# Cross-attention and scan layer: order of the first batch's normalisation, keys, values and loads

## The edit

- VectorE normalises context 0 directly after its own statistics, and takes the statistics of x 0 afterwards.
- ScalarE moves both halves of the transposed context 0 and signals the first; VectorE no longer moves the second. The first keys run in the order (0,0), (1,0), (0,1), (1,1) of output half and input half, and wait for the second input half only before the third product.
- Keys 0 go to unit 2, values 0 to unit 1, and neither waits for a bank. Both leave `singles`. TensorE waits for values 0 to be read before the first scores.
- Queries signal each of their two halves, and scores wait for theirs.
- On the load queue, the key weights go ahead of x 0, and context 1 ahead of the value weights.
- The identity products are 11 and 2 where they were 13 and 3, and write to unit 1.

```diff
-        singles = [("context", 0), ("keys", 0), ("x", 0), ("values", 0), ("context", 1), ("queries", 0), ("x", 1), ("keys", 1),
+        singles = [("context", 0), ("x", 0), ("context", 1), ("queries", 0), ("x", 1), ("keys", 1),
...
         def bank_of(what, n):
-            return bank[bank_number(what, n)]
+
+            return unit[1][:, 2:4] if (what, n) == ("values", 0) else bank[bank_number(what, n)]
+
+        def keys_place(b, g):
+
+            return unit[2][:, 2 * g] if b == 0 else bank_of("keys", b)[:, g]
...
             sp.dma_start(c_in[:, 0, 0], ctx_in[0, 0:P]).then_inc(c_first[0], 16)
+            sp.dma_start(wkv[:, :, 0:H], wkvT[:, :, 0:H]).then_inc(wk_in, 16)
             load_x(0)
-            sp.dma_start(wkv[:, :, 0:H], wkvT[:, :, 0:H]).then_inc(wk_in, 16)
+            load_c(1)
             sp.dma_start(wkv[:, :, H:2 * H], wkvT[:, :, H:2 * H]).then_inc(wv_in, 16)
-            load_c(1)
             sp.dma_start(wq[:], wqT).then_inc(wq_in, 16)
...
-                for k in range(NG if b else 1):
+                for k in range(NG):
                     last = act.activation(cnT[b % 2][:, k], bank_of("context", b)[:, k], ACT.Identity,
                                           scale=g1[:, k:k + 1], bias=beta1[:, k:k + 1])
+                    if b == 0 and k == 0:
+                        last.then_inc(c_halves, 1)
...
                 for g in range(NG):
-                    last = act.activation(qT[b][:, g], bank_of("queries", b)[:, g], ACT.Identity, bias=bq[:, g:g + 1])
-                last.then_inc(q_done, 1)
+                    act.activation(qT[b][:, g], bank_of("queries", b)[:, g], ACT.Identity, bias=bq[:, g:g + 1])\
+                        .then_inc(q_done, 1)
...
             context_statistics(0)
+            normalise(c_in, 0, 2, c_rstd[0], c_normed[0])
             state_statistics(0)
-            normalise(c_in, 0, 2, c_rstd[0], c_normed[0])
-            dve.wait_ge(vecs_in, 16)
-            dve.wait_ge(cT_psum, 1)
-            dve.tensor_scalar(cnT[0][:, 1], unit[0][:, 0], g1[:, 1:2], beta1[:, 1:2], ALU.mult, ALU.add)\
-                .then_inc(c_second_half, 1)
             normalise(x_in, 0, 0, x_rstd[0], x_normed[0])
             context_statistics(1)
+            dve.wait_ge(vecs_in, 16)
...
             def keys(b):
+
                 pe.wait_ge(wk_in, 16)
-                pe.wait_ge(cT_done, b + 1)
                 if b == 0:
-                    pe.wait_ge(c_second_half, 1)
-                dst = take_bank("keys", b)
-                for g in range(NG):
-                    for k in range(NG):
-                        last = pe.matmul(dst[:, g], wkv[:, k, P * g:P * g + P], cnT[b % 2][:, k],
-                                         start=(k == 0), stop=(k == NG - 1))
+                    pe.wait_ge(c_halves, 1)
+                else:
+                    pe.wait_ge(cT_done, b + 1)
+                if b:
+                    take_bank("keys", b)
+                for g, k in [(0, 0), (1, 0), (0, 1), (1, 1)] if b == 0 else [(0, 0), (0, 1), (1, 0), (1, 1)]:
+                    if b == 0 and (g, k) == (0, 1):
+                        pe.wait_ge(cT_done, 1)
+                    last = pe.matmul(keys_place(b, g), wkv[:, k, P * g:P * g + P], cnT[b % 2][:, k],
+                                     start=(k == 0), stop=(k == NG - 1))
                 last.then_inc(k_psum, 1)
...
                 pe.wait_ge(k_done, s + 1)
-                pe.wait_ge(q_done, s + 1)
+                pe.wait_ge(q_done, 2 * s + g + 1)
                 take_units("scores", s, g)
...
-            raise_clock(13)
+            raise_clock(11)
             context_transposed(0)
-            raise_clock(3)
+            raise_clock(2)
             keys(0)
             x_transposed(0)
             project_values(0)
             context_transposed(1)
             queries(0)
             x_transposed(1)
+            pe.wait_ge(v_done, 1)
             scores(0, 0)
```

More of the change, by code:

```diff
@@ L136, in xattn_seq_kernel @@
         c_first = sems("c_first", NC)
-        c_second_half = sem("c_second_half")
+        c_halves = sem("c_halves")
         x_second_half = sem("x_second_half")
@@ L244, in bank_of @@
         def bank_of(what, n):
-            return bank[bank_number(what, n)]
+            return unit[1][:, 2:4] if (what, n) == ("values", 0) else bank[bank_number(what, n)]
+        def keys_place(b, g):
+            return unit[2][:, 2 * g] if b == 0 else bank_of("keys", b)[:, g]
         def bank_before(what, n):
+            if (what, n) not in singles:
+                return None
             i = singles.index((what, n))
@@ L253, in single_read @@
         def single_read(what, n):
-            return {"context": (cT_done, n + 1), "x": (xT_done, n + 1), "keys": (k_done, n + 1), "queries": (q_done, n + 1),
+            return {"context": (cT_done, n + 1), "x": (xT_done, n + 1), "keys": (k_done, n + 1), "queries": (q_done, 2 * n + 2),
                     "values": (v_done, n + 1), "turned": (turned_done, n + 1), "setup": (setup_done, n + 1),
@@ L377, in keys @@
                 for g in range(NG):
-                    last = act.activation(kT[b][:, g], bank_of("keys", b)[:, g], ACT.Identity, bias=bk[:, g:g + 1])
+                    last = act.activation(kT[b][:, g], keys_place(b, g), ACT.Identity, bias=bk[:, g:g + 1])
                 last.then_inc(k_done, 1)
@@ L671, in raise_clock @@
                 for _ in range(n):
-                    pe.matmul(unit[2][:, 0, 0:P], ident[:], ident[:], start=True, stop=True)
+                    pe.matmul(unit[1][:, 0, 0:P], ident[:], ident[:], start=True, stop=True)
             def take_bank(what, n):
@@ L696, in context_transposed @@
                 dst = take_bank("context", b)
-                halves = [dst[:, 0], unit[0][:, 0] if b == 0 else dst[:, 1]]
-                transposes(c_in, b, halves, c_normed[b], b < 2).then_inc(cT_psum, 1)
+                transposes(c_in, b, [dst[:, 0], dst[:, 1]], c_normed[b], b < 2).then_inc(cT_psum, 1)
             def x_transposed(b):
@@ L803, in first_scores @@
                 pe.wait_ge(k_done, e + 1)
-                pe.wait_ge(q_done, e + 1)
+                pe.wait_ge(q_done, 2 * e + 2)
                 dst = take_bank("first", e)
```

## What the kernel has to compute

```python
xn, cn = layernorm(x, g1, beta1), layernorm(ctx, g1, beta1)
q, k, v = heads(xn, Wq, bq), heads(cn, Wk, bk), heads(cn, Wv, bv)      # 8 heads of 32
attn = softmax(q @ k.T / sqrt(32))
x = x + (attn @ v) @ W_o.T + b_o
U = (layernorm(x, g2, beta2) @ W_in.T + b_in) @ Bmat                   # 64 wide
s = 0
for t in range(256):  s = silu(s @ A.T) + U[:, t];  states[t] = s      # a scan over the tokens
out = x + states @ Cmat + (probs.mean(axis=1) @ W_prog.T + b_prog)
```

## Where the time went without the edit

| what | value |
|---|---|
| time, median of 3 runs | 205.59 us (205.25 to 205.75) |
| time of the profiled execution | 205.71 us |
| span of its slowest core | 203.6 us (all cores 202.3 to 203.6) |
| mean granted TensorE clock, all cores | 0.995 to 1.000 |
| busy: PE, ACT, DVE, POOL | 95%, 40%, 33%, 16% of the span |
| chain of waits, by engine | PE 88%, DVE 3%, issue 2%, DMA 2%, ACT 2% |

### One profiled run, no edit

One profiled execution on the slowest core, in us unless ns is written; L12 is line 12 of the kernel. 1 busy time (PEld: TensorE's weight loads), 2 busy tenths in 40 slices (PEclk: granted clock), 3 DMA queues, 4 the chain that ended last, 5 costly groups with the idle time before them and its releaser, 6 DMA issues.

```text
span 203.6 us, 8192 instructions; the slowest of 8 cores (202.3 to 203.6 us)
## 1 busy us (share of the span) xinstructions
PE 193.1 (95%) x3730; PEld 120.2 (59%) x3730; DVE 68.1 (33%) x188; ACT 80.6 (40%) x318; POOL 32.7 (16%) x43
## 2 busy tenths in 40 slices
PE   7788999999997999999999999999999999999991
PEld 7667677776775766665675565556556546433221
DVE  3566963545268213123123123123123114100000
ACT  2144376656634733333333333333333333333330
POOL 2225579700001001102002002002001100200000
PEclk9999999999999999999999999999999999999999
DMA  5899800000000000000000000001001001000000
GB/s 130 207 335 187 184 0 3 2 0 3 3 3 0 3 3 3 3 10 22 3 25 10 3 9 22 6 0 34 3 0 32 3 0 29 3 3 27 3 0 26
DMA packets 5714, 6.85 MB, mean 34 GB/s; under 512 B 496, under 2 KB 5168, under 8 KB 5680
## 3 DMA queue, kind: packets, MB, share of 16 engines
q1 hardware_dynamic: 5392, 6.19, 12.2%
q10 hardware_dynamic: 288, 0.14, 0.2%
HBM read 5.28 MB, written 1.05 MB: 31 GB/s over the span
## 4 chain that ended last, share of the span: by engine, by line
PE 88%; DVE 3%; issue 2%; DMA 2%; ACT 2%; SPq 0%; DVEq 0%; ACTq 0%
PE unit L888 34%; PE unit L1093 12%; PE bank L837 6%; PE unit L767 4%; PE bank L895 4%; PE unit L919 4%; PE unit L748 4%; PE bank L734 4%; PE bank L725 3%; PE bank L713 3%; DMA x_in<-in_x 2%; PE unit L930 2%; PE bank L881 2%; PE bank L692 1%; DVE neg_max L506 1%
## 5 line engine op out<-in xcount | busy, mean ns | idle before, releaser
L888 PE MATMUL unit<-packed 128*32 128x192 f32 (+3 forms) x510 | 111.6, 313 | 0.0
L467 ACT ACTIVATE yu<-unit 64x4 f32<-64x4 f32 x255 | 43.9, 172 | 84.3 <-PE unit L1093 84.3
L1093 PEld LDWEIGHTS unit<-yu,packed 128*32 128x32 f32 x1020 | 36.8, 108 | 58.5 <-ACT yu L467 50.3
L1093 PE MATMUL unit<-yu,packed 128*32 128x4 f32 x1020 | 59.1, 183 | 0.1
L888 PEld LDWEIGHTS unit<-packed 128*32 128x32 f32 x510 | 42.6, 110 | 0.0
L837 PE MATMUL bank<-v_aug,probs_exp 128*32 128x33 f32 x896 | 31.6, 202 | 0.0
L342 POOL TENSOR_TENSOR rstd<-rstd,minus_half 128x1 f32<-128x1 f32 x8 | 4.4, 552 | 116.2 <-DVE rstd L623 116.2
L506 DVE TENSOR_REDUCE neg_max<-unit 128x4 f32<-128x1024 f32 x16 | 18.9, 1220 | 3.9 <-PE unit L748 3.5
L837 PEld LDWEIGHTS bank<-v_aug,probs_exp 128*32 128x32 f32 x896 | 19.8, 110 | 0.2 <-issue 0.2
L398 ACT ACTIVATE probs_exp<-unit 128x1024 f32<-128x1024 f32 x16 | 15.9, 1025 | 6.3 <-PE unit L771 6.3
L919 PE MATMUL unit<-packed,oT 128*32 128x128 f32 x224 | 12.3, 281 | 0.0
(11 more groups left out here) (118 smaller groups left out, 202.3 us busy)
## 6 DMA issues: line engine op xcount, KB each, us to landing
x_in<-in_x SPq DMA_DIRECT2D x4, 256.0 KB, 7.9
resid<-in_x SPq DMA_DIRECT2D x4, 256.0 KB, 11.8
out<-out_sb SPq DMA_DIRECT2D x8, 128.0 KB
c_in<-in_ctx SPq DMA_DIRECT2D x3, 256.0 KB, 8.2
packed<-in_pack SPq DMA_DIRECT2D x1, 736.0 KB, 9.1
wkv<-in_wkvT SPq DMA_DIRECT2D x2, 256.0 KB, 6.4
wq<-in_wqT SPq DMA_DIRECT2D x1, 256.0 KB, 7.7
prob_in<-in_ctxb_2048x SPq DMA_DIRECT2D x1, 256.0 KB, 7.9
```

What stands on the lines that cost most here:

```text
L467: act.activation(yu[0:S, t // TO, :, t % TO], z_bank, ACT.Silu).then_inc(y_ready, 1)
L888: pe.matmul(clock_bank[:, 0:columns], aT2[:, 0:HD], woT[:, 0, 0:columns], start=True, stop=True, tile_position=(0, P - HD))
L1093: z = pe.matmul(z_bank[HD * i:HD * i + HD], aT2[:, HD * i:HD * i + HD], yu[:, (t - 1) // TO, :, (t - 1) % TO], start=True, stop=True, tile ...
```

## Measured

Change in run time: -0.53%.

| | before | after |
|---|---|---|
| time, median | 205.64 us (205.25 to 206.21) | 204.81 us of six executions; 204.73 us (204.04 to 205.08) of five |
| ratio, 95% interval | | 0.9947 (0.993 to 0.9964), 1.1 us less (0.7 to 1.4) |
| profiled execution, and span of its slowest core | 205.71, 203.6 us | 204.04, 201.9 us |
| first scores, median of the 8 cores (range) | 17.78 us (16.95 to 18.22) | 16.49 us (15.98 to 16.81) |
| mean granted TensorE clock, all cores | 0.995 to 1.000 | 0.995 to 1.000 |

The account below looks back on a forecast made before the run. The order of waits in the first 18 us, ending in VectorE's chain to x 1, was taken to set the first scores: 17.9 less 17.0 gives 0.9 us, from 205.6 to 204.7 us, range 203.9 to 205.6.

Parts of the forecast that it names:

- Context 0 earlier, by 1.1 us: VectorE, start of kernel: context 0 normalised at about 5.95 us instead of 7.08, bringing transposes, move and keys forward 1.1 us.
- The key weights moved ahead of x 0, so that they are in time: Load queue: the earlier keys need their weights landed by 7.9 us; in x's place on the queue they should be.
- x 0 at about 8.0 us, x 1 normalised by 16.5, scores near 17.0: VectorE and GpSimd chain: x 0 lands about 8.0 us, normalised from 10.3, context 1 by 13.8, then x 1, first scores.
- the 2 us that TensorE alone could have had: TensorE before the first scores: with earlier keys and both bank waits gone, it alone could reach them about 2 us earlier.
- TensorE works without gaps from 24.5 us, so an earlier start of the scores is kept to the end: From 24.5 us to the scan: TensorE has no gaps, so the scores' lead, 0.9 us, was expected kept to the end.
- Query halves signalled apart, worth nothing here because the transposes of x 1 hide them: Before the first scores: separate query halves are worth up to 0.4 us, but hide behind the transposes of x 1.

## Looking back

### Why the prediction was right, and where a term was off

The kernel was forecast 0.9 us faster, at 204.7 us, and is 1.1 us faster by the ratio of 0.9947 (0.7 to 1.4 us).

**Main cause.** The gain comes from an earlier start of the first scores, 16.49 us instead of 17.78 (medians of the cores). They wait for x 1, which VectorE starts to normalise at the same time as before (15.33 and 15.34 us). What changed is that TensorE's own work no longer comes after that: the scores start 1.16 us behind it, before some 2.4 us. Two parts did this. With keys 0 and values 0 in idle places, so that values and queries wait for no bank, and nothing else changed, the kernel took 1.5 us less (ratio 0.9929, 0.9904 to 0.9954); by its trace 1.2 us is that part's, and 0.4 us comes from an earlier landing of x 0 in the traced execution. With context 0 normalised ahead of x's statistics, and nothing else but who moves the transposed context and three fewer identity products, it took 0.9 us less (0.9955). Of that the scores show 0.7 us, and the rest fits a gap of 0.3 us on VectorE that this kernel lacks, told of below; its keys wait for both halves of the context, so it gets less from the early normalisation than the changed kernel could.

**What held the gain back.** With both parts, and the loads in the order of before, the kernel ran in 203.89 us, 1.8 us under the kernel before. The reordered loads gave back 0.9 us of that. With the key weights ahead of it x 0 lands later, at 8.14 us on the profiled core instead of 5.90, and statistics, powers and normalisations of x 0, context 1 and x 1 follow it in a fixed ladder to the scores, 8.6 us from the start of x 0's statistics.

**Context 0 earlier, by 1.1 us: right.** It was forecast to be normalised at about 5.95 us, and was at 6.05 (7.08 before). The keys started at 8.09 us (9.11 before), and the key weights had landed.

**The key weights moved ahead of x 0, so that they are in time: true, but the move wasn't needed.** With x 0 back ahead of them, and all loads as before, keys started at 7.7 to 8.7 us (median 7.94), against 7.5 to 8.3 (median 7.88) in the changed kernel. Of the 16 cores of these two kernels 13 start them 2.03 to 2.05 us after context 0 starts to be normalised, so its own load and normalisation set them. The swap cost 1.4 us at the end of the kernel: with it alone undone, the slowest core of a die at full granted clock took 200.75 us instead of 202.15. No execution of that kernel had both dies at full clock, so its time as a whole is not shown.

**x 0 at about 8.0 us, x 1 normalised by 16.5, scores near 17.0: right, step by step.** Measured on the profiled core: 8.14, 16.34 and 16.76. The forecast named the right last wait, the normalised x 1 ahead of the scores, and so the gain was not the 2 us that TensorE alone could have had. The scores came 0.2 us earlier than forecast: 0.16 us of it because x 1 was normalised that much earlier, the rest because the transposes of x 1 start when its first 128 rows are normalised. The Trainium skill, page "DMA: Bandwidth & Descriptors", section "Two DMAs through the same engine are not ordered", says that within one queue of one DMA engine transfers start in order, and that one may still finish its writes after a later one. The landing of x 0 fits the first half: moved one place back, it came at 8.14 us instead of 5.90.

**TensorE works without gaps from 24.5 us, so an earlier start of the scores is kept to the end: the mis-sized term.** It was kept and grew. Between the slowest cores the lead was 1.13 us at the first scores, 1.49 at the first logits, and 1.7 at the end. The first logits before and after:

```profile
24.48 0.71 PE L767 MATMUL unit<-qT,kT 32*128 32x256 f32 x8 [0.34 <-DVE neg_maxT L513]
22.99 0.71 PE L776 MATMUL unit<-qT,kT 32*128 32x256 f32 x8
```

The first growth is a gap of 0.30 us on VectorE ahead of the third maximum, 0.4 us from first to third, which the kernel before has and the changed one doesn't; TensorE's wait of 0.34 us behind it ended just where the forecast began to count. One more two-element memset on VectorE, put where it is idle, brought the gap back on all cores. So it goes with how many VectorE instructions stand ahead, with the same work and waits, and the page before could not have told that the change would remove it. Its price is 0.3 us: from the first scores to a core's last instruction the median core takes 185.35 us before, 185.07 after the change, and 185.39 with the memset added. Kernel times don't resolve it (204.78 us with the memset, 204.4 to 204.8 in two series without). The last 0.2 us of the lead belongs to the two cores compared: from the first scan step to the end, the median core takes 132.88 us before and 132.97 after.

That the forecast of 0.9 us came so near 1.1 is in part luck, as its sum knew nothing of these 0.3 us; without them about 0.8 us (0.4 to 1.1) are left for the earlier scores.

**Query halves signalled apart, worth nothing here because the transposes of x 1 hide them: nearly right, by the trace only.** The transposes of x 1 end at 16.83 us, and ScalarE has read both halves of queries 0 by 16.76, where the scores start. In the kernels with one signal the scores start 0.14 us after that read at the earliest. So the second signal is worth 0.14 us here, an estimate. No run took it away.

### What to carry to other kernels

When several loads share a queue, put first the one that heads the longest ladder of dependent steps, not the one whose reader comes first in the program. Here x 0 headed 8.6 us of alternating VectorE and GpSimd work, while the keys started no later with their weights behind it. Follow each wait for a bank back and ask whether an idle place exists at that moment: removing two such waits of 0.6 and 0.4 us gained at least as much as normalising the context 1 us earlier (1.5 and 0.9 us, with intervals that overlap). And after a change read the chain again: the new last wait (a load, 1.39 us of idle VectorE) was of the change's own making.

### What the runs showed of the hardware that was not expected

VectorE stood still for 0.3 us at one instruction, its third score maximum. The page names nothing it waited for, and in the kernel before TensorE's score products for it had ended 0.8 us earlier. This was so on every core of the three kernels with 53 VectorE instructions ahead of it (the kernel before, the one with idle places alone, and the changed one with a memset added), and on no core at full granted clock of the kernels with 52. There the instruction at the same place in the list is the next one, behind the maximum of 1.23 us, and a pause of 0.3 us could be hidden by it; no run shows whether it is. The Trainium skill, page "Runtime: NRT & Kernel Launch", section "Instruction fetch mechanics", says that engines take their instructions in blocks and that the cost of crossing into the next is mostly hidden. No run here shows whether this gap is such a crossing; what makes it stays open.
